# Moving set-up work across the stages of a six-block decoder kernel: composed weights, the order of two transposes, and a gate merged into an attention

## The chip, the cores and the metric

The kernel runs on one core of one Trainium2 chip. A core has TensorE (PE: matmuls and transposes; its weight loads are listed as PEld), VectorE (DVE), ScalarE (ACT), GpSimd (POOL) and SyncE (SP, which here only issues DMAs). Each engine works through its own instructions in program order and waits on semaphores. The metric is the device time in microseconds of one execution, the median of several runs; lower is better.

## The reference

The input x is 32 x 128 x 128 (batches, tokens, channels), the context 32 x 77 x 96. Six blocks follow each other, and each is `x = layernorm(x + block(x))`:

```python
x = _layernorm(x + _L0_attn_ref(x, ...))            # a gated recurrence (minGRU)
x = _layernorm(x + _L0_xattn_ref(x, ctx_768, ...))  # cross attention, 16 heads of 8
x = _layernorm(x + _L0_ffn_ref(x, ...))             # 16 experts, top 2 per token
x = _layernorm(x + _L1_attn_ref(x, ...))            # causal attention, 16 heads of 8
x = _layernorm(x + _L1_xattn_ref(x, ctx_768, ...))  # cross attention, 16 heads of 64
x = _layernorm(x + _L1_ffn_ref(x, ...))             # attention whose Wq, Wk, Wv are mixed by a gate
```

The change touches the last three. The second cross attention is

```python
q = x @ Wq;  k = context @ Wk;  v = context @ Wv     # 16 heads x 64
sim = einsum('bhid,bhjd->bhij', q, k) * SCALE
out = einsum('bhij,bhjd->bhid', softmax(sim), v)
return out @ Wo + bo
```

and the last block mixes, for each batch, the weights of 2 of 4 experts:

```python
pooled = hidden_states.mean(axis=1)
logits = relu(pooled @ Wg1 + bg1) @ Wg2 + bg2
vals, idx = top_k(logits, 2);  sm = softmax(vals)
weights = zeros.at[b, idx].set(sm)
Wc = einsum('be,ecd->bcd', weights, W);  bc = weights @ b      # for q, k and v
# then attention with 16 heads of 8, and out @ Wo + bo
```

## The kernel before

All of x stays in SBUF, as tokens by channels (`core.x`) and turned (`core.xT`). The program is a row of stages. Each stage allocates its tiles and semaphores, writes one block of code per engine, and ends in a barrier of all engines; the order inside a stage is the order in which the loops of each engine's function are written.

**The causal attention** (`build_attention8`, name attn1, tiles attn_...) runs over t = 0 ... B + 6. In step t it scores batch t, turns the probabilities of batch t - 1, weighs the values of batch t - 2, turns the result back (`turn_back`, L1055) and closes older batches: `close_step` turns the branch (L1068), multiplies by Wo (L1071) and turns the normalised x (L1075) back to `core.xT`; ScalarE's `copy_closed` moves the results out (L1141 o2T, L1143 xT), VectorE adds the residual and takes statistics (L1230 to L1238), GpSimd normalises (L928, L932). From t = B on there is no new batch: this is the drain. The weights of the next stage (`later`) arrive by DMA early in this stage.

**The second cross attention** (`build_attention64`, name xattn1, shown as xattn_...) doesn't make q, k and v. It first composes the weights of each head: `turn_weights` (L1632) turns wq, wk and wv on TensorE, ScalarE and VectorE copy them from PSUM (L1781, L1783, L1858), `compose` multiplies wk by wq (L1643) and wv by wo (L1650), and the results are copied into `at` and `bt` (L1785 to L1787, L1860, L1862). `contexts` (L1659) then multiplies at and bt with the context of two batches: `uv` holds for each head and context token one column against which xT is scored (L1682), and one column of value times Wo. `first_contexts` does it for the first two batches. The main loop runs over units t of four heads, four units a batch. In step t TensorE does: `score(t)`, `turn(t - 2)` of the probabilities (L1691), in two of four steps a half of `weigh` (L1719), `turn_values(t)` (L1702), and `contexts` for a later pair of batches. VectorE does for unit t the maximum (L1809), the sum of unit t - 1 (L1820), the shift (L1816), then the inverse and the normalising of unit t - 1 (L1824, L1829), and once a batch the residual, statistics and normalising (L1834 to L1850). ScalarE copies pT(t - 2) (L1763), takes the exponential of t (L1755), copies xT once a batch (L1778), copies vo(t) (L1772) and uv (L1750).

**The gate** (`build_gate`) is a stage of its own: six small matmuls with ten small VectorE operations between them, a chain from the pooled x to the chosen experts (`chosen_experts`, L1956), their factors (`gate`, L1977) and the mixed biases (L1979).

**The last attention** (`build_attention8` with `mixed`, name ffn1, shown as ffn_...): SP loads w_o (L881), waits for it, and then for each batch reads the two chosen experts and starts their transfers (L891, four batches ahead); GpSimd multiplies and adds them (`mix`, L908 and L912) for the projections on TensorE (L983 to L985).

## Time and profile before

| | |
|---|---|
| median of 3 runs | 1263.65 us (1263.62 to 1264.09) |
| profiled execution | 1262.89 us, its span 1260.8 us |
| mean granted TensorE clock | 0.949 of full |
| TensorE busy | 1104.0 us (88%) |
| VectorE busy | 951.3 us (75%) |
| ScalarE busy | 859.4 us (68%) |
| GpSimd busy | 468.4 us (37%) |

The stages that the change touches lie in the span as follows: causal attention until 640 us, its drain from 618 on; second cross attention 640.5 to 1018; gate 1018.5 to 1024.4; last attention from 1024.7 to the end. A busy share says how much of the time an engine had an instruction in work; it is an average over stages with different limits. A row of the timeline gives the start and the length of an instruction or of a merged row of equal ones, and in brackets how long the engine had been idle before it and what ended the wait. A matrix product of 32-bit numbers appears as two instructions, a transpose as one.

### The profile page before, as it was taken

To read this page: it belongs to the slowest core of one execution; us is meant where nothing else is said; L and a number is where in the kernel's file an instruction comes from. 1 tells how busy PE (TensorE), PEld (TensorE's weight loads), DVE (VectorE), ACT (ScalarE), POOL (GpSimd) and SP (SyncE) were. 2 spreads that over 40 slices of the span, in tenths; PEclk is the share of its full clock that TensorE was granted. 3 is DMA by queue.
4 is the path that set the end of the run, shared out by engine and by line. 5 is a ranking of instruction groups with operands and counts; after the bars stand their busy time and mean duration, and the time that the engine had idled before them with its cause. 6 is when DMAs were issued, how large, how long until landed. Compare 5 with 4: busy or idle time off the path is not lost. (4 is left out here: it accounts for less than half of the span.)

```text
span 1260.8 us, 27910 instructions
## 1 busy us (share of the span) xinstructions
PE 1104.0 (88%) x10294; PEld 874.8 (69%) x10295; DVE 951.3 (75%) x2361; ACT 859.4 (68%) x1636; POOL 468.4 (37%) x579
## 2 busy tenths in 40 slices
PE   6739999987887899999879999999999927888886
PEld 3427777777346577777668898888988725666664
DVE  5946777758768699999837777777777827999996
ACT  5626888854357588888727666676677616888885
POOL 3966667721002133333310011110111134777774
PEclk9868999987999799999979999999999968999999
DMA  4000000020000200000010000000000012122110
GB/s 113 1 8 2 2 2 2 2 54 1 1 1 2 59 2 2 2 2 2 2 32 1 1 1 1 1 1 1 2 2 1 1 62 80 60 72 73 66 50 18
DMA packets 32472, 24.80 MB, mean 20 GB/s; under 512 B 9930, under 2 KB 32022, under 8 KB 32342
## 3 DMA queue, kind: packets, MB, share of 16 engines
q1 hardware_dynamic: 31766, 23.03, 6.1%
q8 instruction: 86, 1.41, 0.5%
q14 instruction: 44, 0.36, 0.1%
q10 hardware_dynamic: 576, 0.00, 0.0%
HBM read 8.34 MB, written 2.10 MB: 8 GB/s over the span
## 5 line engine op out<-in xcount | busy, mean ns | idle before, releaser
L1607 POOL TENSOR_TENSOR xattn_rstd<-xattn_ve,pow_half 128x1 f32<-128x1 f32 x32 | 17.6, 551 | 329.7 <-DVE xattn_ve L1846 329.7
L1809 DVE TENSOR_REDUCE xattn_negmax<-psum 128x4 f32<-128x308 f32 x128 | 61.3, 479 | 92.9 <-PE psum L1682 92.9
L1750 ACT ACTIVATE xattn_uv<-psum 128x616 f32<-128x616 f32 x124 | 84.8, 684 | 41.4 <-PE psum L1659 41.4
L1755 ACT ACTIVATE xattn_sc<-xattn_sc 128x308 f32<-128x308 f32 x128 | 58.9, 460 | 64.2 <-DVE xattn_sc L1816 60.6
L918 POOL TENSOR_TENSOR xattn_sc<-xattn_sc,xattn_negmax 128x616 f32<-128x616 f32 x64 | 77.8, 1216 | 52.1 <-DVE xattn_negmax L1187 52.1
L1192 DVE TENSOR_REDUCE ffn_negmax<-psum 128x8 f32<-128x1024 f32 x64 | 78.0, 1220 | 25.2 <-PE psum L1000 23.5
L1659 PE MATMUL psum<-ctxT,xattn_at 96*128 96x154 f32 x512 | 89.6, 297 | 1.5 <-DVE xattn_bt L1862 1.4
L1133 ACT ACTIVATE attn_pT<-psum 128x1024 f32<-128x1024 f32 x64 | 65.3, 1020 | 34.2 <-PE psum L1018 34.2
L1682 PE MATMUL psum<-xattn_uv,xT 128*128 128x308 f32 x256 | 87.6, 423 | 0.9 <-DVE xattn_uv L1865 0.9
L1192 DVE TENSOR_REDUCE attn_negmax<-psum 128x8 f32<-128x1024 f32 x64 | 77.8, 1215 | 13.9 <-PE psum L1000 13.9
L1659 PE MATMUL psum<-ctxT,xattn_bt 96*128 96x154 f32 x512 | 87.9, 294 | 0.0
L1133 ACT ACTIVATE ffn_pT<-psum 128x1024 f32<-128x1024 f32 x64 | 65.3, 1020 | 32.0 <-PE psum L1018 32.0
L1719 PE MATMUL psum<-xattn_vo,xattn_pT 128*128 128x128 f32 x640 | 81.8, 275 | 0.0
L1199 DVE TENSOR_TENSOR ffn_sc<-psum,ffn_negmax 128x1024 f32<-128x1024 f32 x64 | 78.4, 1225 | 2.2
L1199 DVE TENSOR_TENSOR attn_sc<-psum,attn_negmax 128x1024 f32<-128x1024 f32 x64 | 78.4, 1225 | 2.2
L1133 ACT ACTIVATE xattn_pT<-psum 77x1024 f32<-77x1024 f32 x64 | 64.9, 1015 | 22.0 <-PE psum L1018 22.0
L1018 PEld LDWEIGHTS psum<-ident,ffn_sc 128*128 128x128 f32 x512 | 55.3, 141 | 32.1 <-issue 21.5
L1719 PEld LDWEIGHTS psum<-xattn_vo,xattn_pT 128*128 128x128 f32 x640 | 76.4, 192 | 0.0
L1018 PE MATMUL psum<-ident,xattn_sc 128*77 128x128 f32 x512 | 70.4, 281 | 5.3 <-ACT xattn_pT L1133 1.7
L1018 PEld LDWEIGHTS psum<-ident,xattn_sc 128*77 128x77 f32 x512 | 56.4, 149 | 26.7 <-issue 26.7
L1659 PEld LDWEIGHTS psum<-ctxT,xattn_bt 96*128 96x128 f32 x512 | 74.6, 190 | 0.0
L1659 PEld LDWEIGHTS psum<-ctxT,xattn_at 96*128 96x128 f32 x512 | 72.1, 190 | 2.5 <-issue 1.6
(321 smaller groups left out, 3222.6 us busy)
## 6 DMA issues: line engine op xcount, KB each, us to landing
ffn_selected<-experts SPq DMA_DIRECT2D x64, 192.0 KB, 2.1
x<-in_x_dram SPq DMA_DIRECT2D x8, 256.0 KB, 4.7
out_dram<-x SPq DMA_DIRECT2D x8, 256.0 KB, 2.3
front_cin<-in_ctx_dram SPq DMA_DIRECT2D x4, 231.0 KB
w_gate<-in_L_ffn_w_gate_dram SPq DMA_DIRECT2D x1, 512.0 KB, 4.3
w_up<-in_L_ffn_w_fc_dram SPq DMA_DIRECT2D x1, 512.0 KB, 6.9
w_down<-in_L_ffn_w_proj_dram SPq DMA_DIRECT2D x2, 256.0 KB, 6.1
xattn_wq<-in_L_xattn_Wq_dram SPq DMA_DIRECT2D x1, 512.0 KB, 4.1
```

Of the source, the lines that this page charges most:

```text
L918: nc.gpsimd.tensor_tensor(sc[:, u % 4, :, :], sc[:, u % 4, :, :], nm, ALU.add).then_inc(shifted, 1)
L1018: mm = nc.tensor.transpose(core.psum[0:nk, T_BANK + j // QUAD, (j % QUAD) * T:(j % QUAD + 1) * T], sc[:, u % 4, j, :], core.ident[:, :])
L1133: nc.scalar.activation(pT[:, b % 2, 2 * h:2 * h + 2, :, :].rearrange("p a j t -> p a (j t)"), core.psum[0:nk, T_BANK:T_BANK + 2, :], ACT.I ...
L1192: nc.vector.tensor_reduce(negmax[:, u % 4, :].rearrange("p (a j) -> p a j", a=2), scores(h), X_AXIS, ALU.max, negate=True).then_inc(max_st ...
L1199: nc.vector.tensor_tensor(sc[:, u % 4, :, :].rearrange("p (a j) n -> p a j n", a=2), scores(h), nm, ALU.add).then_inc(shifted, 1)
L1607: nc.gpsimd.tensor_tensor(rstd[:, b % 2:b % 2 + 1], ve[:, b % 2:b % 2 + 1], core.pow_half[:, 0:1], ALU.pow).then_inc(rstd_done, 1)
L1659: mm = nc.tensor.matmul(out[:, :, a, :], w[:, j, a, :], keys, start=True, stop=True)
L1682: nc.tensor.matmul(core.psum[:, S_BANK + u % 2, 0:QK], core.xT[:, b, :], uv[:, (b // GS) % 2, 0, b % GS, g * QK:(g + 1) * QK], start=True, ...
L1719: mm = nc.tensor.matmul(core.psum[:, Y_BANK, Y_AT], pT[:, b % 2, c, :], vo[:, b % 2, c, :], start=(c == 0), stop=(c == CHUNKS - 1))
L1750: nc.scalar.activation(uv[:, n % 2, :, :, 2 * nk * j:2 * nk * (j + 1)], core.psum[:, bank:bank + 2, 0:WIDE].rearrange("p u (b k) -> p u b ...
L1755: nc.scalar.activation(probabilities(u), probabilities(u), ACT.Exp, scale=scale).then_inc(p_ready, 1)
L1809: nc.vector.tensor_reduce(negmax[:, u % 2, :], scores(u), X_AXIS, ALU.max, negate=True).then_inc(max_step, 1)
```

## The change

Three things are done.

1. The turning and composing of the second cross attention's weights leaves `build_attention64` and goes into the drain of the causal attention: a new argument `compose` gives `build_attention8` the weights and the tiles `at` and `bt`, which, like the four weights, now live in a scope around both stages. TensorE turns wq and wk at the end of step t = B, turns wv and multiplies the keys at t = B + 1, and multiplies the values at t = B + 3, into the banks that the keys' products held. The copies stand in ScalarE's and VectorE's steps from B to B + 5.
2. In the loop of the second cross attention TensorE's `turn_values(t)` moves ahead of `turn(t - 2)` and of the weighing, and ScalarE's `copy_vo(t)` ahead of `copy_pT(t - 2)` and of the exponential.
3. The gate's instructions become part of the last attention's stage: `build_gate` is now `gate_parts`, which returns one function per engine, called at the start of that engine's code. SP issues the load of w_o ahead of the gate and waits for the gate's fifth VectorE step, the index, before it reads the first expert; GpSimd waits for the gate's factors before the first mix, ScalarE for the mixed biases. One barrier goes.

```diff
@@ build_attention8, sync @@
                 prefetch(sp, later, arrived)
                 if mixed:
+                    sp.wait_ge(gate_step, 5)
                     for b in range(B):
@@ build_attention8, gpsimd @@
                 if mixed:
+                    gate_pool(pool)
+                    pool.wait_ge(gate_acted, 4)
                     mix(0)
@@ build_attention8, tensor @@
+                if gating is not None:
+                    gate_tensor(pe)
...
+                def turn_weights(w, rows, bank, ready):
+                    for k in range(PAIRS):
+                        mm = nc.tensor.transpose(core.psum[:, bank + k // 4, (k % 4) * rows:(k % 4 + 1) * rows], w[:, k * 128:(k + 1) * 128],
+                                                 core.ident[0:rows, 0:rows])
+                    mm.then_inc(ready, 1)
+
+                def compose_keys():
+                    pe.wait_ge(wqT_done, 1)
+                    pe.wait_ge(wkT_done, 1)
+                    for k in range(PAIRS):
+                        for a in range(2):
+                            rows = slice(D64 * a, D64 * a + D64)
+                            mm = nc.tensor.matmul(core.psum[0:CC, 2 * a + k // 4, (k % 4) * C:(k % 4 + 1) * C], wkT[rows, k, :], wqT[rows, k, :],
+                                                  start=True, stop=True, tile_position=(D64 * a, 0))
+                    mm.then_inc(a_ready, 1)
+
+                def compose_values():
+                    pe.wait_ge(a_even, 1)
+                    pe.wait_ge(a_odd, 1)
+                    pe.wait_ge(wvT_done, 1)
...
+                    if compose is not None and t == B:
+                        pe.wait_ge(arrived, 16 * len(later))
+                        pe.wait_ge(shifted, 2 * B)
+                        turn_weights(cq, C, 0, wq_turned)
+                        turn_weights(ck_, CC, 2, wk_turned)
+                    if compose is not None and t == B + 1:
+                        pe.wait_ge(pT_ready, 2 * B)
+                        turn_weights(cv, CC, 4, wv_turned)
+                        compose_keys()
+                    if compose is not None and t == B + 3:
+                        compose_values()
@@ build_attention8, scalar @@
+                if gating is not None:
+                    gate_scalar(act)
+                    act.wait_ge(gate_acted, 5)
...
+                    if compose is not None and t == B:
+                        act.wait_ge(wk_turned, 1)
+                        nc.scalar.activation(wkT[:, :, :].rearrange("p (a k) c -> p a (k c)", a=2), core.psum[:, 2:4, 0:4 * CC], ACT.Identity).then_inc(wkT_done, 1)
...
+                    if compose is not None and t == B + 3:
+                        act.wait_ge(a_ready, 1)
+                        nc.scalar.activation(at[:, :, 0, :], core.psum[0:CC, 0:2, :].rearrange("p a (k c) -> p (a k) c", k=4), ACT.Identity).then_inc(a_even, 1)
...
@@ build_attention8, vector @@
+                    if compose is not None and t == B:
+                        dve.wait_ge(wq_turned, 1)
+                        nc.vector.tensor_copy(wqT[:, :, :], core.psum[:, 0:2, :].rearrange("p a (k c) -> p (a k) c", k=4)).then_inc(wqT_done, 1)
+                    if compose is not None and t == B + 2:
+                        dve.wait_ge(a_ready, 1)
+                        nc.vector.tensor_copy(at[:, :, 1, :], core.psum[0:CC, 2:4, :].rearrange("p a (k c) -> p (a k) c", k=4)).then_inc(a_odd, 1)
+                    if compose is not None and t == B + 4:
+                        dve.wait_ge(b_ready, 1)
...
@@ build_attention64, tensor @@
-                turn_weights()
-                compose()
                 first_contexts()
                 for t in range(UNITS + 3):
                     if t < UNITS:
                         score(t)
+                    if t < UNITS:
+                        turn_values(t)
                     if 0 <= t - 2 < UNITS:
                         turn(t - 2)
...
-                    if t < UNITS:
-                        turn_values(t)
@@ build_attention64, scalar @@
                 for t in range(UNITS + 5):
+                    if t < UNITS:
+                        copy_vo(t)
                     if 0 <= t - 2 < UNITS:
                         copy_pT(t - 2)
...
-                    if t < UNITS:
-                        copy_vo(t)
@@ build @@
-            lambda: build_gate(core, gate, chosen_experts, mixed_bias, pooled, g_w1, g_b1, g_w2, g_b2, g_be),
             lambda: build_attention8(core, "ffn1", T, None, None, None, mixed=(gate, mixed_bias, experts, chosen_experts),
-                                     close_wo_load=inp['L1_ffn_Wo'][:, :], close_v_bias=mixed_bias[:, 2, :], last=True),
+                                     close_wo_load=inp['L1_ffn_Wo'][:, :], close_v_bias=mixed_bias[:, 2, :], last=True,
+                                     gating=(gate, chosen_experts, mixed_bias, pooled, g_w1, g_b1, g_w2, g_b2, g_be)),
```

The order on TensorE at the drain's end, before. Two closing steps follow each other, after them comes the last weighing (L1042), and the composing begins only behind the stages' branches:

```order
L1055 MATMUL psum<-ident,attn_oT 128x128 x4
L1068 MATMUL psum<-ident,branch 128x128
L1071 MATMUL psum<-wT,attn_o2T 128x128
L1075 MATMUL psum<-ident,x 128x128
L1042 MATMUL psum<-attn_pT,va 32x128 x16
L1055 MATMUL psum<-ident,attn_oT 128x128 x4
L1068 MATMUL psum<-ident,branch 128x128
L1071 MATMUL psum<-wT,attn_o2T 128x128
L1075 MATMUL psum<-ident,x 128x128
L1068 MATMUL psum<-ident,branch 128x128
L1071 MATMUL psum<-wT,attn_o2T 128x128
L1075 MATMUL psum<-ident,x 128x128
```

The same place after the change, from the closing step ahead of the last weighing (L1164, L1167 and L1171 are the closing step's three, L1138 the weighing, L1176 the turning of weights, L1186 the keys' products):

```order
L1171 MATMUL psum<-ident,x 128x128
L1176 MATMUL psum<-ident,xattn_wq 128x128 x8
L1176 MATMUL psum<-ident,xattn_wk 128x96 x8
L1138 MATMUL psum<-attn_pT,va 32x128 x16
L1151 MATMUL psum<-ident,attn_oT 128x128 x4
L1164 MATMUL psum<-ident,branch 128x128
L1167 MATMUL psum<-wT,attn_o2T 128x128
L1171 MATMUL psum<-ident,x 128x128
L1176 MATMUL psum<-ident,xattn_wv 128x96 x8
L1186 MATMUL psum<-attn_wqT,attn_wkT 96x128 x16
L1164 MATMUL psum<-ident,branch 128x128
L1167 MATMUL psum<-wT,attn_o2T 128x128
```

Sixteen transposes now stand between a closing step and the last weighing, eight more and sixteen products between the next two closing steps.

In the loop of the second cross attention, TensorE, two units that hold no weighing, before (L1682 score, L1691 probabilities, L1702 values, L1659 contexts):

```order
L1682 MATMUL psum<-xattn_uv,xT 128x308
L1691 MATMUL psum<-ident,xattn_sc 128x128 x2
L1702 MATMUL psum<-ident,xattn_uv 128x128 x3
L1659 MATMUL psum<-ctxT,xattn_at 128x2x77 x2
L1659 MATMUL psum<-ctxT,xattn_bt 128x2x77 x2
L1682 MATMUL psum<-xattn_uv,xT 128x308
L1691 MATMUL psum<-ident,xattn_sc 128x128 x3
L1702 MATMUL psum<-ident,xattn_uv 128x128 x2
```

and after:

```order
L1806 MATMUL psum<-xattn_uv,xT 128x308
L1826 MATMUL psum<-ident,xattn_uv 128x128 x3
L1815 MATMUL psum<-ident,xattn_sc 128x128 x2
L1787 MATMUL psum<-ctxT,xattn_at 128x2x77 x2
L1787 MATMUL psum<-ctxT,xattn_bt 128x2x77 x2
L1806 MATMUL psum<-xattn_uv,xT 128x308
L1826 MATMUL psum<-ident,xattn_uv 128x128 x2
L1815 MATMUL psum<-ident,xattn_sc 128x128 x3
```

The values' transposes (now L1826) stand between the score and the probabilities' transposes (now L1815).

ScalarE in the drain after the change (L1270 copy of pT, L1259 of oT, L1278 and L1280 of the closing step's o2T and xT):

```order
L1270 ACTIVATE attn_pT<-psum 128x1024
L1302 ACTIVATE attn_wkT<-psum 128x768
L1278 ACTIVATE attn_o2T<-psum 128x128
L1280 ACTIVATE xT<-psum 128x128
L1259 ACTIVATE attn_oT<-psum 128x512
L1305 ACTIVATE attn_wvT<-psum 128x768
L1278 ACTIVATE attn_o2T<-psum 128x128
L1280 ACTIVATE xT<-psum 128x128
```

The two copies of turned weights (L1302, L1305) each stand ahead of a closing step's copies; before, the closing step's followed directly.

## Rows read from the trace of the kernel before

**Rows 1.** Windows: length; busy PE, PEld, DVE, ACT, POOL; clock, DMA share, GB/s.

```profile
626.00:628.00 2.00, 1.23 (x12) 0.99 (x10) 1.07 (x5) 1.12 (x2) 0.00 (x0) 1.00 0.00 0
...
630.00:632.00 2.00, 1.61 (x8) 1.36 (x8) 0.59 (x3) 0.34 (x1) 0.10 (x1) 0.66 0.00 0
...
644.00:646.00 2.00, 1.98 (x29) 1.83 (x29) 0.00 (x0) 1.44 (x2) 1.22 (x3) 0.92 0.46 139
...
690.00:1000.00 310.00, 305.93 (x2238) 275.39 (x2237) 225.44 (x726) 214.21 (x472) 38.01 (x82) 1.00 0.00 1
...
1020.00:1022.00 2.00, 0.04 (x1) 0.04 (x1) 1.69 (x12) 0.20 (x1) 0.00 (x0) 0.50 0.00 0
```

**Rows 2.** The waits, 690 to 1000 us: engine, line, releaser, total us, times, longest.

```profile
PEld psum L1691 <- DVE xattn_sc L1829: 18.2, 29, 1.0
```

**Rows 3.** Timeline, start of the second cross attention: start, length, engine, line, instruction.

```profile
640.53 1.57 PEld L1632 LDWEIGHTS psum<-ident,xattn_wq 128*128 128x128 f32 x8 [0.89 <-issue]
...
643.82 0.81 ACT L1781 ACTIVATE xattn_wkT<-psum 128x768 f32<-128x768 f32 x1 [3.56 <-PE psum L1632]
...
644.74 1.80 PEld L1643 LDWEIGHTS psum<-xattn_wqT,xattn_wkT 64*96 64x96 f32 x32 [0.17 <-issue]
...
646.80 1.22 DVE L1860 COPY xattn_at<-psum 96x1024 f32<-96x1024 f32 x1 [3.04 <-PE psum L1643]
...
649.88 0.56 PEld L1659 LDWEIGHTS psum<-ctxT,xattn_at 96*128 96x128 f32 x4 [1.59 <-issue]
```

**Rows 4.** Timeline, drain of the causal attention.

```profile
626.96 0.27 PE L1075 MATMUL psum<-ident,x 128*128 128x128 f32 x1
...
628.08 0.27 ACT L1143 ACTIVATE xT<-psum 128x128 f32<-128x128 f32 x1
...
628.57 0.84 PEld L1042 LDWEIGHTS psum<-attn_pT,va 128*32 128x32 f32 x32 [1.58 <-issue]
...
633.24 0.18 PEld L1068 LDWEIGHTS psum<-ident,branch 128*128 128x128 f32 x1 [1.49 <-issue]
...
639.49 0.45 PE L1075 MATMUL psum<-ident,x 128*128 128x128 f32 x1 [1.36 <-POOL x L932]
```

**Rows 5.** Timeline, one batch in the loop of the second cross attention.

```profile
799.98 0.32 PEld L1682 LDWEIGHTS psum<-xattn_uv,xT 128*128 128x128 f32 x2
...
801.61 0.47 DVE L1816 TENSOR_TENSOR xattn_sc<-psum,xattn_negmax 128x308 f32<-128x308 f32 x1
...
802.10 0.32 PEld L1682 LDWEIGHTS psum<-xattn_uv,xT 128*128 128x128 f32 x2
...
803.03 0.31 PEld L1691 LDWEIGHTS psum<-ident,xattn_sc 128*128 128x128 f32 x3 [0.61 <-DVE xattn_sc L1829]
...
803.58 0.56 PEld L1659 LDWEIGHTS psum<-ctxT,xattn_at 96*128 96x128 f32 x4
...
804.60 0.32 PEld L1682 LDWEIGHTS psum<-xattn_uv,xT 128*128 128x128 f32 x2
...
811.17 0.32 PEld L1682 LDWEIGHTS psum<-xattn_uv,xT 128*128 128x128 f32 x2
```

**Rows 6.** Groups of instructions, 690 to 1000 us, ScalarE's copy of vo: mean in ns.

```profile
L1772 ACT ACTIVATE xattn_vo<-psum 128x384 f32<-128x384 f32 (+1 forms) x112 | 48.3, 431 | 1.2 <-PE psum L1702 0.3
```

**Rows 7.** Timeline, gate and opening of the last attention.

```profile
1018.50 0.30 PEld L1924 LDWEIGHTS psum<-pooled,gate_w 128*128 128x128 f32 x2 [1.35 <-issue]
...
1020.29 0.15 DVE L1956 FIND_INDEX8 chosen_experts<-gate_top,gate_lg 32x8 uint32<-32x8 f32 x1
...
1024.68 0.35 SPq L881 DMA_DIRECT2D ffn_w_o<-in_L_ffn_Wo_dram  x1
...
1027.35 21.76 SPq L891 DMA_DIRECT2D ffn_selected<-experts  x16
...
1031.48 1.47 POOL L908 TENSOR_TENSOR ffn_weighted<-ffn_selected,gate 128x768 f32<-128x768 f32 x1 [12.56 <-DMA ffn_selected<-experts]
```

**Rows 8.** DMA issues, 1015 to 1060 us: size, median us to landing.

```profile
ffn_w_o<-in_L_ffn_Wo_dram SPq DMA_DIRECT2D x1, 64.0 KB, 1.8
```

252 lines of the change are left out of this document (115 added, 137 removed).

## The prediction

> **What bounds the kernel now.** I read four views, in this order: the page's busy shares, the windows, the waits, and the timeline at the three places that the change touches. The page puts TensorE ahead of VectorE and ScalarE, but its shares are averages over stages with different limits, so the windows come next. In the middle of the second cross attention ("xattn", units of four heads, four units a batch) TensorE's busy time is 305.9 of 310 us at full clock, VectorE's is 225.4 and ScalarE's 214.2 [rows 1]: that stage is bound by TensorE. Around it lie two stretches in which no engine is full: the drain of the causal attention into the composing of weights (626 to 650 us), and the gate into the last attention (1018.5 to 1034 us). They are bound by chains of waits, so there I read the timeline. Is TensorE really full in the loop? The waits say not quite: before the turning of probabilities (L1691) its weight loads waited 18.2 us in 29 places for VectorE's normalised scores, and 28 batches lie in that window, so about once a batch [rows 2].
>
> **Part one: weights composed in the drain.** Removed is what stands between the start of the xattn stage (first transpose at 640.53) and its first context product (649.88): 9.35 us [rows 3]. At that point nothing but composing runs on TensorE; the four small bias and memset items of the stage beside it are done long before they are needed, and the experts' prefetch on SP's queue is not waited for there. All of it goes.
>
> The same instructions come back in the drain, in TensorE's, ScalarE's and VectorE's program order between the closing steps, and each closing step there is a chain TensorE, ScalarE or VectorE, GpSimd, TensorE. So I ask at each insertion what the idle time there covers [rows 3, 4].
> - Turning wq and wk stands ahead of the weighing of the last batch (628.57). At full clock the loads of sixteen transposes, eight of them 96 columns wide, take about half of what they took at 640.5 to 643.4 at the lower clock, where the first eight took 1.57: 1.5 us in all. ScalarE's copy of wkT (0.81) waits for them and now stands ahead of the xT copy (628.08) that releases the weighing. Transposes from 627.2 (the end of the closing step's last, 626.96 and 0.27) to 628.7, copy from 628.9 to 629.7, o2T and xT to 630.2, weighing at 630.3: 1.7 us late.
> - Turning wv (0.64) and the 32 half-height products of the keys (1.8 us of loads) stand ahead of the closing step that began at 633.24. That step had 1.49 us of idle loads before it, some 1.3 of them free; 2.4 less 1.3 leaves 1.1 us.
> - VectorE's copy of half of the composed keys (1.22) stands ahead of the next sum of the residual, with ScalarE's half on the same step, and meets a gap of the same size: 0.5 us. The value products (1.8) stand ahead of a later closing step with a like gap: 0.4 us.
> Together 3.7 us on the drain; net gain of this part 9.35 - 3.7 = 5.65 us. Bounds: from below, the drain grows by the whole 9.35 and nothing is left; from above, the copies and products find all the idle time and 9.35 go. I stay near the step-by-step sum, because the row before each step shows its own gap.
>
> The clock. It was granted in full (2.4 GHz) at 626 to 628 us, 0.66 on average at 630 to 632, and 0.92 at 644 to 646 [rows 1]: TensorE had worked in short pieces from 628 on, and came back to the higher level after it had been busy without a gap since 640.5. The last closing steps ran at 1.2 GHz: L1075 took 0.45 us there against 0.27 before [rows 4]. With the composing products between them TensorE is busier in the drain, which may keep the higher level and give back up to about 1.2 us over six steps (0.18 and a little for the product beside it). Against it: what ran in the slow stretch at the start of the stage was composing, and now context products stand there. The slow stretch reached from 640.5 to about 644.2 (0.92 on average over 644 to 646 is 0.3 us at half); 3.7 us at half rate would cost them 1.8 us. I set the two against each other and take 0.
> The Trainium skill (TensorE: Matmul & The Clock Gate, Part 1) states that the array falls to half rate when it has been idle and that the first products after a pause run at that rate. By that rule alone part one would give 5.65 - 1.8 = 3.85 us. The trace shows the same fall and return [rows 1]; which side of it the new drain lands on is what the first rival below is about.
>
> **Part two: values turned ahead of probabilities.** One batch, four units, took 811.17 - 799.98 = 11.19 us. The first two units take 2.12 and 2.50 us from score to score, the other two, which also hold the weighing, 6.57 together [rows 5]. The first two have the same TensorE work, five transposes, the context products and one score; they differ by 0.38. The difference is the wait: the loads stood 0.61 us, until 803.03, for VectorE's normalised probabilities. VectorE's chain began with the score of the unit before (799.98) and holds, in this unit alone, the add and the first statistics of a batch as well, so it releases TensorE 3.05 us after that score. The values (two transposes) don't depend on it. Before, they followed the turning (three transposes), and the contexts began at 803.58, 0.55 us after the release: five transposes of 0.107 us. After, the values run inside the wait, and the contexts follow the release by three transposes, 0.32 us. Gain 0.55 - 0.32 = 0.23 us a batch, once a batch, over 32 batches 7.4 us. A part of the wait stays: 0.61 less 0.21 is more than nothing. In the other units the weighing or the plain order covers the chain, and 29 waits for 28 batches say the same; they give nothing.
> ScalarE's order changes too: vo copy first, exponential after the pT copy. The exponential's input ends 2.1 us after the unit's score (801.61 and 0.47, for 799.98), and by then vo (0.43 [rows 6]) and pT, of the same size, are copied: in the tightest unit the turning starts 0.93 after the score, so the pT copy ends at about 1.9. The uv copy, which stood behind exponential and vo, comes earlier by the vo copy. Bounds: nothing, if the wait is refilled; and 0.66 us a batch, 21 us, if the whole difference to the bare TensorE work goes (an estimate of 10.53 us, from 0.107 us a transpose, 1.02 for a unit's contexts, 804.60 - 803.58, and 0.51 for a score). I take 7.4, since 0.23 is read from one release and its followers.
>
> **Part three: gate and last attention in one stage.** SP issued the load of w_o at 1024.68, after the gate's end; then came the first expert, at 1027.35, and GpSimd began to mix at 1031.48 [rows 7]. w_o took 1.8 us to land [rows 8], which leaves 2.67 - 1.8 = 0.87 us for SP to read the chosen expert, and 4.13 us from the first expert to the mix. Now the stage starts where the gate did, at about 1018.50. w_o goes out at once and has landed at 1020.3; the index that SP waits for is there at 1020.44. So the index decides, by a hair: first expert at 1020.46 + 0.87 = 1021.33, mix at 1025.46, later than the gate's factors, for which GpSimd waits too and which are ready before the gate's end (1024.68 at the latest). Gain 1031.48 - 1025.46 = 6.0 us, whole, since everything in the opening of the last attention hangs on that mix. GpSimd's iota, ScalarE's first exponential and the gate's bias products run beside the experts' transfer; they are needed only after the first mix. Bounds: 1.8 us if the first expert goes out only after the gate's end (w_o's landing alone is saved), 6.2 if the index cost nothing. The clock was 0.50 here [rows 1] and will be again: TensorE has nothing to do between gate and mix in either order.
>
> **The sum.** 5.65 + 7.4 + 6.0 = 19.05 us. The profiled execution took 1262.89 us (span 1260.8 and 2.1 around it), which becomes 1243.8; the median of the runs, 1263.65, is 0.76 above it, and gives 1244.6 us.
>
> **Rivals.**
> 1. The drain gives nothing: the inserted work is at 1.2 GHz and each copy is on the closing chain, so the drain grows by about 8 us and the first contexts are slow. For it: the closing steps already ran at the lower level, and at that rate the same 32 products take twice 1.8 us. Against: TensorE was still at full rate where the first insertions fall. Time 1244.6 + 5 = about 1249.6. Chance 0.20.
> 2. The wait is refilled: VectorE's chain is relative to the previous score, and something else of it stretches, so a batch stays at 11.19. For it: the wait's end is set by VectorE. Against: what follows the release is shorter by two transposes whatever its time. 1244.6 + 7.4 = 1252.0. Chance 0.08.
> 3. The loop gives more, because the rest of the 0.66 us a batch goes in part as well, 0.19 us a batch: 1244.6 - 6 = 1238.6. Chance 0.08.
> 4. Slower than before: the exponential held behind the vo and pT copies. Its place is ScalarE in each of 128 units, its price the vo copy's 0.43 us a unit, since then exponential, sum, inverse and norm are all late by it and TensorE waits again. 128 x 0.43 = 55 us, less parts one and three (11.65): about 1307. It decides as soon as the pT copy ends later than 2.1 us after the score, and the delay also has to outlast the 0.7 us or more between the exponential's end and the sum that reads it. Against it: ScalarE is busy 214 of 310 us [rows 1]. Chance 0.03.
> 5. The merging does not do all it says, because the first expert is still issued only after the gate's end: 1244.6 + 4.2 = 1248.8. In the program SP waits for the index step alone, so 0.04.
>
> **How the numbers follow.** Forecast 0.57, own range 1241 to 1248; rivals 0.20, 0.08, 0.08, 0.03, 0.04. The bounds of part one (0 to 9.35) and part three (1.8 to 6.2) reach 1240.7 and 1254.5 together, and part two adds 6 below and 7.4 above in its rivals. I take 1238.5 to 1252.5, one rival at a time and not two, which leaves out the slow case and the far ends, about 0.15. What can be told from no change is 0.2%, 2.5 us. All cases but the fourth are faster by more than that, so faster 0.95, within 0.2% 0.02, slower 0.03.
>
> **What would show it.** Part one: the first context product right after the start of the xattn stage, and from the drain's last transpose ahead of the insertion (626.96 before) to it 17.3 us where there were 22.9. Part two: a batch of 10.96 us, its second unit 2.27, still one wait of about 0.4 us before the probabilities' turning. Part three: mix 7.0 us after the gate's first product (13.0 before), first expert 2.8 after it. I am wrong if a batch keeps 11.19, if the drain grows by over 6 us, or if the mix is released by anything but the experts' transfer.

## The result and the profile after

The changed kernel takes 1244.07 us (median of 4 runs, 1243.7 to 1245.51) against 1263.87 for the kernel before (4 runs beside it, 1263.62 to 1266.63): a ratio of 0.9841, 95% interval 0.9824 to 0.9858, so 19.8 us less. The forecast was 1244.6. The profiled execution of after is the longest of its four, 1245.51 us with a span of 1243.6, and that of before (1262.89) lies 1.0 us under the median, so this pair of traces shows 17.2 of the 19.8 us.

I cut both traces at the same instructions (us; "x" is the closing step's transpose ahead of the first insertion, "first contexts" the stretch from the first context product to the first score):

| stretch | before | after | difference |
|---|---|---|---|
| start to x | 626.85 | 626.38 | -0.47 |
| x to first context product | 23.03 | 17.07 | -5.96 |
| first contexts | 9.53 | 11.21 | +1.68 |
| loop (first score to gate) | 359.09 | 352.29 | -6.80 |
| gate's first product to first mix | 12.98 | 7.33 | -5.65 |
| first mix to end | 229.32 | 229.32 | 0 |

The differences sum to 17.2 us, as the spans do. One row gives time back, and its reason is also in the loop's row. The windows show it (length; busy time of PE, PEld, DVE, ACT, POOL; granted clock, DMA share, GB/s), first two of before:

```profile
636.00:638.00 2.00, 1.05 (x4) 0.51 (x4) 0.92 (x4) 0.28 (x1) 0.99 (x3) 0.50 0.00 0
...
642.00:644.00 2.00, 2.00 (x14) 2.00 (x13) 1.23 (x1) 0.18 (x1) 0.07 (x1) 0.50 0.20 54
```

and after:

```profile
630.00:632.00 2.00, 1.29 (x33) 1.02 (x23) 0.00 (x0) 0.60 (x1) 0.00 (x0) 0.79 0.03 8
632.00:634.00 2.00, 2.00 (x12) 2.00 (x12) 1.16 (x5) 0.00 (x0) 0.00 (x0) 0.50 0.00 0
...
644.00:646.00 2.00, 2.00 (x13) 2.00 (x13) 0.00 (x0) 0.69 (x1) 0.37 (x2) 0.70 0.24 60
646.00:648.00 2.00, 2.00 (x10) 2.00 (x10) 0.80 (x1) 0.00 (x0) 0.54 (x2) 0.50 0.06 13
690.00:990.00 300.00, 298.65 (x2207) 272.62 (x2207) 223.40 (x717) 211.22 (x466) 36.98 (x80) 1.00 0.01 1
1000.00:1002.00 2.00, 2.00 (x11) 2.00 (x11) 0.05 (x1) 0.00 (x0) 0.00 (x0) 0.50 0.01 4
```

Before, the clock stood at 0.50 (1.2 GHz) from 632 to 644 us, that is in the end of the drain and the start of the next stage. After, it falls to 0.50 for a short while at 632 us, is full again from 636 on, and falls once more under the first contexts. A third fall is at 1000 us, under the last batch's weighing, which before ran at full clock. Two stretches are the price: the first contexts (11.21 us for 9.53), and that weighing, here before and after:

```profile
1012.09 2.31 PEld L1719 LDWEIGHTS psum<-xattn_vo,xattn_pT 128*128 128x128 f32 x20
...
998.99 3.64 PEld L1843 LDWEIGHTS psum<-xattn_vo,xattn_pT 128*128 128x128 f32 x20
```

In the loop's middle TensorE is busy 298.65 of 300 us; before it was 305.93 of 310 [rows 1].

The drain of after (timeline: start, length, engine, line, operation, names, shapes, count, idle time before and its releaser):

```profile
626.49 0.90 PEld L1176 LDWEIGHTS psum<-ident,xattn_wq 128*128 128x128 f32 x8
...
628.33 0.81 ACT L1302 ACTIVATE attn_wkT<-psum 128x768 f32<-128x768 f32 x1 [1.39 <-PE psum L1176]
...
629.70 0.84 PEld L1138 LDWEIGHTS psum<-attn_pT,va 128*32 128x32 f32 x32 [1.59 <-issue]
...
633.07 1.40 PEld L1176 LDWEIGHTS psum<-ident,xattn_wv 96*128 96x128 f32 x8
634.66 1.78 PEld L1186 LDWEIGHTS psum<-attn_wqT,attn_wkT 64*96 64x96 f32 x32 [0.19 <-issue]
...
636.58 0.14 PEld L1164 LDWEIGHTS psum<-ident,branch 128*128 128x128 f32 x1
...
639.51 1.80 PEld L1197 LDWEIGHTS psum<-xattn_wo,attn_wvT 64*96 64x96 f32 x32 [0.81 <-ACT xattn_at L1308]
...
643.45 0.56 PEld L1787 LDWEIGHTS psum<-ctxT,xattn_at 96*128 96x128 f32 x4 [0.99 <-issue]
```

All of composing (L1176 to L1197) now lies between closing steps. The keys' products cover the next closing step's idle time altogether: at 636.58 it follows without a gap, where before a closing step had 1.49 us of it [rows 4]. The stage itself opens with context products (643.45).

One batch of the loop, its first two units (the score L1806 opens a unit; L1826 turns values, L1815 probabilities, L1787 are contexts, L1943 is the normalising that the probabilities' turning waits for):

```profile
802.62 0.32 PEld L1806 LDWEIGHTS psum<-xattn_uv,xT 128*128 128x128 f32 x2
...
804.74 0.32 PEld L1806 LDWEIGHTS psum<-xattn_uv,xT 128*128 128x128 f32 x2
...
805.13 0.40 PEld L1826 LDWEIGHTS psum<-ident,xattn_uv 128*128 128x128 f32 x2
805.16 0.46 DVE L1943 TENSOR_TENSOR xattn_sc<-xattn_sc,xattn_rden 128x308 f32<-128x308 f32 x1
...
805.67 0.31 PEld L1815 LDWEIGHTS psum<-ident,xattn_sc 128*128 128x128 f32 x3
...
805.95 0.56 PEld L1787 LDWEIGHTS psum<-ctxT,xattn_at 96*128 96x128 f32 x4
...
806.98 0.32 PEld L1806 LDWEIGHTS psum<-xattn_uv,xT 128*128 128x128 f32 x2
```

The release is still 3.05 us after the score of the unit before (802.62 to 805.67), as it was [rows 5]. But the contexts now start 0.28 us behind it and not 0.55, so the second unit takes 2.24 us instead of 2.50. The view of the waits from 690 to 980 us has no row for PEld at all; its 18.2 us of before [rows 2] are gone.

The gate and the opening of the last attention:

```profile
1006.94 0.35 SPq L972 DMA_DIRECT2D ffn_w_o<-in_L_ffn_Wo_dram  x1
1006.95 0.50 PEld L825 LDWEIGHTS psum<-pooled,gate_w 128*128 128x128 f32 x2 [1.36 <-issue]
...
1009.05 0.15 DVE L855 FIND_INDEX8 chosen_experts<-ffn_top,ffn_lg 32x8 uint32<-32x8 f32 x1
...
1010.20 21.73 SPq L983 DMA_DIRECT2D ffn_selected<-experts  x16
...
1014.28 1.47 POOL L1000 TENSOR_TENSOR ffn_weighted<-ffn_selected,gate 128x768 f32<-128x768 f32 x1 [6.98 <-DMA ffn_selected<-experts]
```

w_o goes out beside the gate's first product, the first expert 1.0 us after the index (1009.20), and the mix is released by the experts' transfer.

### The profile page after: what moved, and what is told of

It reads as the page before. It is cut to its first block and busy times, and to the rows that moved or that the text cites. A ratio compares the mean times of both kernels' runs of the same rounds, so it can differ in the third digit from the quotient of the medians.

```text
span 1243.6 us, 27900 instructions
## 1 busy us (share of the span) xinstructions
PE 1100.5 (88%) x10294; PEld 879.9 (71%) x10295; DVE 951.1 (76%) x2361; ACT 858.5 (69%) x1636; POOL 468.3 (38%) x579
## 3 DMA queue, kind: packets, MB, share of 16 engines
q1 hardware_dynamic: 31766, 23.03, 6.2%
## 5 line engine op out<-in xcount | busy, mean ns | idle before, releaser
L1343 DVE TENSOR_REDUCE ffn_negmax<-psum 128x8 f32<-128x1024 f32 x64 | 78.1, 1220 | 19.2 <-PE psum L1096 17.3
L1787 PE MATMUL psum<-ctxT,xattn_at 96*128 96x154 f32 x512 | 89.3, 297 | 1.0 <-PEq L968 0.8
L1787 PE MATMUL psum<-ctxT,xattn_bt 96*128 96x154 f32 x512 | 88.8, 296 | 0.0
L1270 ACT ACTIVATE attn_pT<-psum 128x1024 f32<-128x1024 f32 x64 | 65.3, 1020 | 33.9 <-PE psum L1114 33.9
L1806 PE MATMUL psum<-xattn_uv,xT 128*128 128x308 f32 x256 | 87.6, 423 | 0.9 <-DVE xattn_uv L1973 0.9
L1270 ACT ACTIVATE ffn_pT<-psum 128x1024 f32<-128x1024 f32 x64 | 65.3, 1020 | 32.0 <-PE psum L1114 32.0
L1270 ACT ACTIVATE xattn_pT<-psum 77x1024 f32<-77x1024 f32 x64 | 64.9, 1015 | 22.1 <-PE psum L1114 22.1
L1787 PEld LDWEIGHTS psum<-ctxT,xattn_bt 96*128 96x128 f32 x512 | 75.6, 192 | 0.0
L1787 PEld LDWEIGHTS psum<-ctxT,xattn_at 96*128 96x128 f32 x512 | 73.0, 191 | 1.4 <-issue 1.0
```

Of the source, the lines that this page charges most:

```text
L1270: nc.scalar.activation(pT[:, b % 2, 2 * h:2 * h + 2, :, :].rearrange("p a j t -> p a (j t)"), core.psum[0:nk, T_BANK:T_BANK + 2, :], ACT.I ...
L1343: nc.vector.tensor_reduce(negmax[:, u % 4, :].rearrange("p (a j) -> p a j", a=2), scores(h), X_AXIS, ALU.max, negate=True).then_inc(max_st ...
L1787: mm = nc.tensor.matmul(out[:, :, a, :], w[:, j, a, :], keys, start=True, stop=True)
L1806: nc.tensor.matmul(core.psum[:, S_BANK + u % 2, 0:QK], core.xT[:, b, :], uv[:, (b // GS) % 2, 0, b % GS, g * QK:(g + 1) * QK], start=True, ...
```

## The experiments

The theory (called A where its letter stands): each part works at the place named and by that alone, and the losses against the plain sum come from the clock. The main rivals: the parts lean on one another; in the loop TensorE's order does it alone; in the gate w_o's place ahead of the experts decides.

**Each part alone.** e1_compose is after with parts two and three taken back; e2_order and e3_gate are before with part two, and with part three, put in.

> The kernel before with part one alone (weights turned and composed in the drain of the causal attention; loop order and gate as before). My theory: the drain grows by about 3.2 to 3.7 us, the 9.35 us at the start of the cross attention go, and the first context products lose 0 to 1.8 us wherever the clock is at the lower level: 4 to 6 us faster, 1258 to 1260 us. In its trace the weighing of the last batch is held by ScalarE's copy of wkT, and the first context product stands at the start of the stage. Rival (every inserted copy is on the closing chain): drain longer by 8 us or more, time within 1.5 us of the kernel before.

> The kernel before with part two alone (TensorE turns values ahead of probabilities, ScalarE copies vo ahead of pT and the exponential). My theory: the second unit of each batch falls from 2.50 to about 2.24 us, a batch from 11.19 to 10.93, 32 batches 8.3 us, less what a lower clock at the end of the stage takes: 6.5 to 8.5 us faster, 1255.3 to 1257.3 us. Rival (the gain of the changed kernel came from elsewhere and the wait is refilled once the opening of the stage is as before): a batch keeps 11.1 to 11.2 and the time stays within 1.5 us.

> The kernel before with part three alone (gate and last attention as one stage). My theory: from the gate's first product to the first mix 7.0 to 7.3 us instead of 13.0, the rest of the last attention unchanged: 5.6 to 6.0 us faster, 1257.9 to 1258.3 us. With parts one and two alone at 4 to 6 and 6.5 to 8.5 the three then add up to the 19.8 us measured for all. Rival (the parts lean on each other through the clock of TensorE): the three gains alone sum to less than 17 or more than 22 us.

Medians 1256.78, 1255.04 and 1257.92 us against 1264.78 of before on the same chip; ratios 0.9932 [0.9913, 0.9952], 0.9919 [0.9899, 0.9939], 0.9938 [0.9917, 0.9959]. By the traces' own stretches: e1 takes 26.82 us from x to the first score where before takes 32.56 (-5.74); e2's loop is 350.73 (-8.36), its second unit 2.24; e3's way from gate to mix is 7.32 (-5.66). Each part thus gains in its own stretch at least what after gains there (4.28, 6.80, 5.65). Over the whole span the three traces look smaller (differences from before in us):

| stretch | e1 | e2 | e3 |
|---|---|---|---|
| start to x | +1.42 | +0.86 | -0.49 |
| x to first score | -5.74 | +0.18 | +0.15 |
| loop | +1.70 | -8.36 | +1.59 |
| gate's first product to first mix | +0.34 | +0.31 | -5.66 |
| first mix to end | -0.12 | -0.19 | -0.19 |
| span | -2.4 | -7.2 | -4.6 |

The trace of before is one in which the last weighing and the gate's first product ran at full clock; e1's weighing took 3.66 us for 2.31, and that is most of its +1.70. The drain of e1 alone grew by 1.9 us where 3.2 to 3.7 were expected. Do the parts lean on one another? By their own stretches they don't show it: 5.74 + 8.36 + 5.66 = 19.8. But the medians differ from before by 8.0, 9.7 and 6.9, 24.6 us in all, and more than 22 was the sign told for leaning. Each interval is about 2.5 us to either side, so four such ratios leave some 5 us open (an estimate), as much as 24.6 is above 19.8. The medians therefore don't exclude it, and those 5 us stay unexplained.

**Part two, engine by engine.** In e4_order_pe TensorE alone turns values first; in e7_order_act ScalarE alone copies vo first:

```diff
 # e4, TensorE
                     if t < UNITS:
                         score(t)
+                    if t < UNITS:
+                        turn_values(t)
                     if 0 <= t - 2 < UNITS:
                         turn(t - 2)
...
-                    if t < UNITS:
-                        turn_values(t)
 # e7, ScalarE
+                    if t < UNITS:
+                        copy_vo(t)
                     if 0 <= t - 2 < UNITS:
                         copy_pT(t - 2)
...
-                    if t < UNITS:
-                        copy_vo(t)
```

> Part two on TensorE alone: values ahead of probabilities there, ScalarE's order as before (pT copy, exponential, xT, vo copy, uv copy). In the kernel before, the context products of the second unit started only 0.05 us after the end of ScalarE's uv copy, which stands behind the exponential and the vo copy. Theory A (two chains end together there, the probabilities' and the uv copy's): moving the values on TensorE shortens only the first, the context products stay where the uv copy lets them start, the second unit stays at 2.45 to 2.55 us, and the time is within 2 us of the kernel before. Theory B (only the wait for the probabilities counts, as my prediction's 0.23 us a batch assumes): the same 6.5 to 8.5 us as with both orders changed.

> Part two on ScalarE alone: vo copy ahead of pT copy and exponential, TensorE's order as before. The uv copy is earlier, but the values and the contexts still follow the probabilities' release by five transposes. Theory A: the second unit falls by the 0.05 us at most that the uv copy held the contexts: 2.44 to 2.50 us, 0 to 2 us faster. A rival for it: in this order ScalarE's vo copy waits at the front for transposes that TensorE issues behind the weighing, and the pT copy and the exponential wait behind it; then the whole chain gets later in every unit, up to a microsecond each, and the kernel becomes 30 us or more slower. I give this rival an even chance: the order of TensorE and that of ScalarE may belong together.

e4: 1266.66 us, ratio 1.0012 [1.0001, 1.0023]. TensorE's half alone gives nothing, if anything a loss. In the trace of before ScalarE's uv copy ends at 803.53, 0.05 us ahead of the context products that read it (803.58 [rows 5]):

```profile
802.85 0.68 ACT L1750 ACTIVATE xattn_uv<-psum 128x616 f32<-128x616 f32 x1
```

The loads and ScalarE's work of e4 in the same unit:

```profile
803.16 0.32 PEld L1682 LDWEIGHTS psum<-xattn_uv,xT 128*128 128x128 f32 x2
804.12 0.20 PEld L1702 LDWEIGHTS psum<-ident,xattn_uv 128*128 128x128 f32 x2 [0.64 <-issue]
804.16 0.41 PE L1702 MATMUL psum<-ident,xattn_uv 128*128 128x128 f32 x2 [0.18 <-ACT xattn_vo L1772]
...
803.17 0.46 ACT L1755 ACTIVATE xattn_sc<-xattn_sc 128x308 f32<-128x308 f32 x1 [0.35 <-DVE xattn_sc L1816]
803.54 0.47 ACT L1772 ACTIVATE xattn_vo<-psum 128x384 f32<-128x384 f32 x1
803.91 0.68 ACT L1750 ACTIVATE xattn_uv<-psum 128x616 f32<-128x616 f32 x1
...
804.64 0.56 PEld L1659 LDWEIGHTS psum<-ctxT,xattn_at 96*128 96x128 f32 x4
```

The values' turning (L1702) came early in the program but stood 0.64 us: it writes the PSUM that the vo copy of the unit before (L1772) still had to empty, and that copy stands behind the exponential (803.17); the matmul's row names it as the releaser. The contexts again start 0.05 us behind the uv copy (804.59, 804.64). The unit stays at 2.50 us. A wait of 0.34 us of the same kind stands in the next unit, so the batch takes 11.26 us for 11.19, and that is the small loss. TensorE now waited for ScalarE as long as it had waited for VectorE. e7: 1262.89 us, ratio 0.9993 [0.9982, 1.0004], with the 0.61 us wait for VectorE in place and a second unit of 2.46. So neither half does it (0 and about 0.04 us a batch), both together give 0.26: before the change two chains, VectorE's probabilities and ScalarE's copies, ended within a few hundredths of each other. The rival told for e7 with an even chance, 30 us slower, didn't come.

**The other end of the same wait.** VectorE's add and first statistics of a batch stand in the chain that releases TensorE. e5_after_dve moves them behind the normalising in after, e6_before_dve in before:

```diff
-                    if r == 0 and 0 <= b < B:
-                        add_y(b)
                     if 0 <= t - 1 < UNITS:
                         invert(t - 1)
-                    if r == 0 and 0 <= b < B:
-                        statistics(b)
                     if r == 1 and 0 <= b < B:
                         aggregate(b)
                     if 0 <= t - 1 < UNITS:
                         norm(t - 1)
+                    if r == 0 and 0 <= b < B:
+                        add_y(b)
+                        statistics(b)
```

> The changed kernel, and in the cross attention's loop VectorE's add of the residual and its statistics move behind the normalising of the unit before (once a batch). My theory: these two are why VectorE's chain is longer in one unit of four, so the chain ends about 0.4 us earlier there, the rest of the wait before the probabilities' turning goes, and the second unit falls from 2.24 to 2.11 us like the first, which has the same TensorE work: 32 x 0.13 = 4 us faster than the changed kernel, about 1240 us. Rival (the add, now later, holds the weighing that needs the bank, or the uv copy sets the start): the second unit stays at 2.24, or another unit grows by as much, and the time is within 1.5 us of the changed kernel.

> The kernel before, with the same move on VectorE alone (add and statistics behind the normalising), TensorE's and ScalarE's order as before. Theory A (two chains end together at the context products of the second unit: the probabilities' and the uv copy's, which stands behind exponential and vo copy): the first chain gets 0.4 us shorter, the second sets the start, the unit stays at 2.45 to 2.50 us, time within 2 us of the kernel before. Theory B (only the probabilities' chain counts): the unit falls to 2.12, 32 x 0.38 = 12 us faster.

e5's second unit is 2.12 us (800.55 to 802.67), as long as the first; the probabilities' loads (L1815) follow the values' without a wait:

```profile
800.55 0.32 PEld L1806 LDWEIGHTS psum<-xattn_uv,xT 128*128 128x128 f32 x2
...
801.31 0.36 PEld L1815 LDWEIGHTS psum<-ident,xattn_sc 128*128 128x128 f32 x3
...
802.67 0.32 PEld L1806 LDWEIGHTS psum<-xattn_uv,xT 128*128 128x128 f32 x2
```

A batch is 0.12 us shorter, but the loop as a whole by 3.0 and not by the 4 expected (349.29 against after's 352.29, both with the slow last weighing). e5's median is 1242.27 (1239.67 to 1245.01), 0.9833 [0.9809, 0.9857]: the interval holds after's 0.9841, so only the traces show this gain. e6: 1265.43, 1.001 [1.0001, 1.002]; the same edit in the old order gives nothing. Its timeline says why:

```profile
803.90 0.31 PEld L1691 LDWEIGHTS psum<-ident,xattn_sc 128*128 128x128 f32 x3 [0.31 <-DVE xattn_sc L1829]
...
804.02 0.68 ACT L1750 ACTIVATE xattn_uv<-psum 128x616 f32<-128x616 f32 x1
...
804.75 0.56 PEld L1659 LDWEIGHTS psum<-ctxT,xattn_at 96*128 96x128 f32 x4 [0.31 <-ACT xattn_uv L1750]
```

Half of the wait for VectorE went (0.61 to 0.31), and the contexts then waited 0.31 for ScalarE's uv copy. That is the second chain again, seen from the other side.

**The clock in the drain.** e8_busy_drain is after with 41 transposes of the identity into PSUM columns that are free by then, placed in TensorE's idle time between closing steps:

```diff
+                def keep_busy(n, bank):
+                    for _ in range(n):
+                        nc.tensor.transpose(core.psum[:, bank, 384:512], core.ident[:, :], core.ident[:, :])
...
+                    if compose is not None and t == B + 1:
+                        keep_busy(6, 5)
...
+                    if compose is not None and t == B + 5:
+                        keep_busy(8, 4)
```

> The changed kernel with 41 transposes of the identity, read by nobody, in TensorE's idle gaps of the drain. Theory (the lower clock costs what I read from the rows: context products 11.2 instead of 9.5 us, and one closing step with the turning of wv at 1.2 GHz): granted clock full from 626 us to the loop, context products back to 9.5 us, drain about 1 us shorter, together 2 to 2.7 us faster than the changed kernel, near 1242 us. Rival (the filler itself delays the steps behind it, or the clock falls all the same): 0 to 2 us slower.

1241.7 us (1239.64 to 1242.28), 0.9817 [0.9801, 0.9834]: 2.4 us below after's median, with intervals that overlap. The windows of e8:

```profile
632.00:634.00 2.00, 2.00 (x30) 1.66 (x19) 0.18 (x2) 0.60 (x1) 0.00 (x0) 1.00 0.04 8
634.00:636.00 2.00, 2.00 (x32) 1.89 (x32) 1.36 (x6) 1.12 (x3) 0.42 (x1) 1.00 0.02 4
644.00:646.00 2.00, 2.00 (x16) 2.00 (x17) 0.00 (x0) 0.69 (x1) 0.54 (x2) 1.00 0.14 37
646.00:648.00 2.00, 2.00 (x18) 2.00 (x17) 0.80 (x1) 0.65 (x1) 0.59 (x2) 1.00 0.11 29
```

The clock stays full where after had 0.50 and 0.70. The stretch from x to the first score in seven profiled kernels, of which nothing differs but the filler:

| kernel | x to first context product | first contexts | together |
|---|---|---|---|
| after | 17.07 | 11.21 | 28.28 |
| e1 | 15.62 | 11.20 | 26.82 |
| e10 | 15.62 | 11.21 | 26.83 |
| e5 | 15.62 | 9.53 | 25.15 |
| e8, e9, e11 (filler) | 15.96 to 15.97 | 9.53 to 9.54 | 25.50 |

Without filler the time goes with the clock of the execution: it fell in the drain in one of four and under the contexts in three of four, and in none of the three with filler. The filler costs 0.35 against the best case and gains 1.3 against the mean of the four (26.77). Three executions against four are few, and the whole times of e8 still spread by 2.6 us.

**w_o behind the experts.** e10_wo_behind issues w_o after the first batch's two experts, and SP no longer waits for it:

```diff
-                for dst, src in weights:
-                    sp.dma_start(dst, src).then_inc(loaded, 16)
...
+                        if b == 0 and gating is not None:
+                            for dst, src in weights:
+                                sp.dma_start(dst, src).then_inc(loaded, 16)
```

> The changed kernel with w_o's load issued behind the first batch's two experts, so that SP waits for the gate's index alone. Theory (the index decides, w_o lands 0.4 us earlier): first expert 3.2 to 3.3 us after the gate's first product as in the changed kernel, time the same within 0.5 us. Rival (w_o's landing and SP's wait on it still hold the first expert): it goes out up to 0.9 us earlier, with the same gain in time.

1244.0 us (1241.83 to 1246.15), 0.985 [0.9833, 0.9868]: no change from after. The timeline of e10:

```profile
1002.79 0.30 PEld L825 LDWEIGHTS psum<-pooled,gate_w 128*128 128x128 f32 x2 [1.35 <-issue]
...
1004.57 0.15 DVE L855 FIND_INDEX8 chosen_experts<-ffn_top,ffn_lg 32x8 uint32<-32x8 f32 x1
1005.66 2.25 SPq L984 DMA_DIRECT2D ffn_selected<-experts  x2
1007.95 0.61 SPq L987 DMA_DIRECT2D ffn_w_o<-in_L_ffn_Wo_dram  x1
```

With w_o out of the way the first expert still goes out 0.94 us after the index (1004.72), against 1.00 in after, so the index and SP's reading of it decide. It left 2.87 us after the gate's first product and not 3.2 to 3.3, because here the gate ran at full clock (0.30 for the first loads, where after has 0.50). From that product to the mix e10 takes 6.95 us against 7.33; e11 below, with w_o ahead and the gate at full clock, takes 7.02.

**Towards a better kernel.** e11_dve_drain is e5 and e8 together; e9_all adds filler in the last units of the loop, behind the gate, and in the opening of the last attention:

```diff
 # e9, over e11
+                    else:
+                        pe.wait_ge(uv_done, FIRST_UV + UNITS - PAIRS)
+                        for _ in range(6):
+                            nc.tensor.transpose(core.psum[:, UV_BANK, 0:128], core.ident[:, :], core.ident[:, :])
...
                     gate_tensor(pe)
+                    fill(26)
```

> The changed kernel with VectorE's add and statistics behind the normalising, the filler transposes in the drain, and the same filler (unread transposes of the identity) in TensorE's gaps at the end of the cross attention, between the gate and the first mixed projection, and between that and the first scores of the last attention. Theory: 4 us from the loop and 2 to 2.7 from the drain as in those runs, and behind them the slow stretches go: the last weighing (3.64 against 2.31 us) 1.3, the gate 0.3, and the first two scores of the last attention (2.09 against 1.14 us each) and what stands between them 2 to 3 us; in all 8 to 11 us faster than the changed kernel, 1233 to 1236 us. Rival: filler in the last two batches and behind the first mix is in the way of work that becomes ready meanwhile, so that beyond the drain and the loop nothing is gained: 1237 to 1239 us.

> The changed kernel with VectorE's add and statistics behind the normalising and the filler in the drain, nothing else. If the two gains are independent (loop 4 us, drain and first contexts 1.5 to 2.7 us): 5.5 to 6.7 us faster than the changed kernel, 1237.5 to 1239 us. If the clock's phase alone decided what the drain's filler gained, 1240 us.

e11: 1237.9 us (1235.68 to 1239.73), 0.9796 [0.978, 0.9812]: 6 us faster than after, and its interval doesn't touch after's. e9: 0.9828 [0.9813, 0.9842]; one of its six executions took 3787.74 us and is left out, and the median of the other five is 1241.23. With the late filler e9 is 3.3 us slower than e11; neither the 1233 to 1236 of the theory nor the rival's 1237 to 1239 was met. Its trace:

```profile
987.51 0.69 PEld L1892 LDWEIGHTS psum<-ident 128*128 128x128 f32 x6
988.17 0.30 PEld L1829 LDWEIGHTS psum<-xattn_uv,xT 128*128 128x128 f32 x2
...
1008.55 3.49 PEld L1058 LDWEIGHTS psum<-ident 128*128 128x128 f32 x17
```

The six transposes (L1892, 0.69 us) stand straight behind the weighing and ahead of a score (L1829); in e11 the score follows the weighing there without idle time. In other units at the end of the loop TensorE did have idle time and took the filler into a part of it. Together the loop is 351.35 us against e11's 347.83. That the filler behind the gate paid anything is not shown: from mix to end e9 takes 228.87, e11 230.26, but e8, which has no filler there, 228.98, and from the gate's product to the mix e9 and e11 both take 7.02. e11 needed no filler for its last weighing, which ran at full clock in the profiled execution:

```profile
993.41 2.31 PEld L1859 LDWEIGHTS psum<-xattn_vo,xattn_pT 128*128 128x128 f32 x20
```

## Why the prediction was right, step by step

The total was right within 0.6 us, and the mechanisms of all three parts are the ones in the traces. But that closeness is partly luck: the sizes of the drain, the clock and the loop were off. With the drain as in e1 and e10 (5.7 us) and the other two parts read between traces of like clocks (8.4 and 6.0), they give 20.1 for the 19.05 of the sum.

- **The drain, 5.65.** Predicted 17.3 us from the drain's last transpose to the first context product; measured 16.96 (17.07 from the loads). That agreement is luck, since it is the one execution in which the clock fell in the drain; e1, e5 and e10 take 15.62 from the loads. By steps, the lateness against before: the weighing's loads began 3.32 us behind those of the transpose x (629.70, 626.38), before 1.72 (628.57, 626.85): 1.6 late for 1.7 predicted; keys' products ahead of the closing step at 636.58 as told, value products before a later one; and the last transpose of all 3.3 late in after, for 3.7 predicted, but 1.9 in e5. So 3.7 us was too much by 1.8 where the clock held. From x to the first score, which counts the contexts too, the four executions without filler gain 5.8 on average (32.56 - 26.77), but one gained 7.4 and one 4.3.
- **The clock, taken as 0.** This is the term with the least ground. I set a gain of 1.2 in the closing steps against a loss of 1.8 in the contexts and crossed them out. In e1 and e10 both came, a drain 1.45 us shorter than after's and contexts 1.67 longer than before's; in e5 the gain came without the loss; in after's profiled run the loss came (+1.68) and little of the gain. So 0 is near the mean and wrong by 1.4 to 1.8 in single executions: it is a spread of about 3 us, a term for the range and not for the sum. The last weighing lost another 1.3 (3.64 us against 2.31 at full clock), a place I had not looked at. The trace of before could not have shown the spread, but its 0.66 [rows 1] showed that the clock does fall in this stretch. The rule cited in the prediction is that the array falls to half rate after idling (the Trainium skill, TensorE: Matmul & The Clock Gate, Part 1). After's trace agrees with 0.50 at 632 to 634 us, behind the pieces of work at 630 to 632; e5's, with the same pieces, kept 1.00, so idling alone doesn't settle it here. The rule's result for part one, 3.85 us, is near the profiled run's 4.28, and 1.9 below the mean of the four.
- **The loop, 7.4.** Mis-sized by 1.0: 0.23 us a batch was predicted and e2 measured 0.26 (8.36 / 32), since the turning of three probabilities takes 0.28 and not 0.32. A wait of 0.4 us was to be left before the probabilities; it is 0.14 (805.53 to 805.67), for the values' two loads took 0.40 behind the score's products and not 0.21. In after's profiled run the low clock at the end hides 1.3 to 1.6 of it (6.80).
- **ScalarE's order, taken as harmless.** I counted it as costing nothing, which held, and as doing nothing, which didn't: e4 shows that without it part two gives 0. The sum came out right because the change had both halves.
- **The gate, 6.0.** The two traces give 5.65, but they compare a gate that began at full clock (12.98) with one at the lower level (7.33). At like clocks the term held: 13.3 (e1, e2) to 7.33, and 12.98 to 7.02 (e11), 5.96 each. The mix was due 7.0 us after the gate's first product, a value read at full clock, though the prediction expected 0.50: of the 0.35 more in after 0.31 is the index, there after 2.25 us and not 1.94. The first expert was due 2.8 us after the gate's first product: 3.25 in after, 2.94 (e11) and 2.87 (e10) at full clock. The index decided and not w_o (e10).
- **The rivals.** Rival 1 (drain gives nothing) is out, but its second half, slow first contexts, is what happened in the profiled run. Rival 2 (wait refilled) and 4 (exponential too late) are out in after, and rival 2 is what e4 does. Rival 3, more from the loop, came in part with e5's further edit: 3.0 us over the loop of the 6 told. Rival 5 is out: the expert left before the gate's end.

What stays open: what tips the clock in one execution and not in another, and why the gains of the three parts' medians sum to 5 us more than those of their stretches.

## What to carry to other kernels

Where an engine waits, look for the chain that ends second before pricing the removal of the first. Here two in-order engines that hand a buffer to each other had to be reordered together, and either edit alone measured as nothing. Work moved into a drain costs what its step's idle time doesn't cover, read row by row, but give its clock a range and not a value. Filler products in real idle time of the drain went with a full clock in three executions of three, at 0.35 us; filler ahead of work that is ready delays that work. Only separate profiles of each part, cut at the same instructions, showed differences of 1 to 2 us that the medians' spread hides.

## What the runs showed of the hardware

- The same instructions over the same stretch took 25.15, 26.82, 26.83 and 28.28 us in four kernels' executions, with granted clocks between 0.50 and 1.00 in its windows; the repeated runs of one kernel spread by 1.8 us (after) to 5.3 us (e5). The intervals of the ratios reach 0.11% to 0.24% to either side, so the 2.5 us (0.2%) that the prediction took as the least that can be told is about right for medians of four, and most of the terms of 1 to 2 us can only be read from the traces.
- With 41 extra transposes in the drain the clock stood at 1.00 in all windows of e8 shown above, and all three kernels with them took the same 25.50 us.
- The last batch's weighing, the same 20 loads, took 2.31 us in before, e2, e4, e7, e8, e10 and e11, and 3.41 to 3.94 us in after, e1, e3, e5 and e6.
- From the index in SBUF to the first expert's DMA issue SP needs 0.94 to 1.0 us, longer than the 0.87 that I had worked out.
